# x and the last stage's weights loaded in 21 pieces behind the experts' stores

### Which function is being tuned?

```python
x = x + L0_ffn(einsum('bct,bcd->bdt', x, w0[cond0]))   # attention + mixture of experts
x = x + L1_ffn(einsum('bct,bcd->bdt', x, w1[cond1]))   # mixture of low-rank maps

# L0_ffn, second half: 32 experts, top 4 of each token, and one shared expert
g = einsum('th,ehi->tei', xf, weg); u = einsum('th,ehi->tei', xf, weu)
moe_y = einsum('tei,eih->th', silu(g) * u * cw[:, :, None], wed)
out = resid2 + moe_y + shared

# L1_ffn
h = relu(x @ W1 + b1); alpha = softmax(h @ W2 + b2)
out = sum_k alpha_k * (U_k @ (V_k @ x))
```

### What was edited?

Each load is split and issued behind its own store: eight pieces of x, four of U, four of V, two of W1, and b1, W2, b2, behind stores 3, 5, 7, ... 43. The semaphores' counts follow.

```diff
+LATER_L1 = KR // P + 2 * HC + HC + 3
...
+            x_tiles = x.rearrange("(i b) c t -> i (b c) t", b=BT)
+            later = [(x_again[:, i, :], x_tiles[i], ld_again) for i in range(NT)]
+            later += [(ut_sb[:, m, :], u_t[:, m, :], ld_l1) for m in range(KR // P)]
+            later += [(vt_sb[:, hc, n:n + KR // 2], v_t[:, hc, n:n + KR // 2], ld_l1)
+                      for hc in range(HC) for n in (0, KR // 2)]
+            later += [(w1_sb[:, hc, :], w1[:, hc, :], ld_l1) for hc in range(HC)]
+            later += [(b1_sb, b1, ld_l1), (w2_sb, w2, ld_l1), (b2_sb, b2.broadcast_to([P, NSUB]), ld_l1)]
+            assert len(later) == NT + LATER_L1
+            later_loads = {3 + 2 * j: load for j, load in enumerate(later)}
+
             for n in range(MOE_TILES):
                 store_y(n)
-                if n == 4:
-                    sp.dma_start(x_again, x.rearrange("(i b) c t -> (b c) i t", b=BT)).then_inc(ld_again, 16)
-                if n == 10:
-                    sp.dma_start(ut_sb, u_t).then_inc(ld_l1, 16)
-                if n == 14:
-                    sp.dma_start(vt_sb, v_t).then_inc(ld_l1, 16)
-                if n == 18:
-                    for dst, src in ((w1_sb, w1), (b1_sb, b1), (w2_sb, w2), (b2_sb, b2.broadcast_to([P, NSUB]))):
-                        sp.dma_start(dst, src).then_inc(ld_l1, 16)
+                if n in later_loads:
+                    dst, src, done = later_loads[n]
+                    sp.dma_start(dst, src).then_inc(done, 16)
...
-            act.wait_ge(ld_l1, 16 * 6)
+            act.wait_ge(ld_l1, 16 * LATER_L1)
...
-                dve.wait_ge(ld_again, 16)
+                dve.wait_ge(ld_again, 16 * NT)
```

More of the change, by code:

```diff
@@ L1141, in _ @@
             dve.wait_ge(shared_added, NT)
-            dve.wait_ge(ld_l1, 16 * 6)
+            dve.wait_ge(ld_l1, 16 * LATER_L1)
             combine(0)
@@ L1509, in _ @@
             down(NM - 1)
-            pe.wait_ge(ld_l1, 16 * 6)
+            pe.wait_ge(ld_l1, 16 * LATER_L1)
             pe.wait_ge(wbd_ready[1], 16 * BT)
```

### What did one profiled run look like?

How to read it: one execution, slowest core, us unless ns; L and a number is a source line. 1 busy time by engine, 2 the same in 40 slices (tenths; PEclk the granted TensorE clock), 3 DMA queues, 4 the chain that set the end, 5 groups by cost and what they waited for, 6 DMA issues and landing times.

```text
span 380.4 us, 7360 instructions
## 1 busy us (share of the span) xinstructions
PE 360.0 (95%) x2507; PEld 257.3 (68%) x2507; DVE 229.2 (60%) x680; ACT 141.4 (37%) x441; POOL 174.1 (46%) x161
## 2 busy tenths in 40 slices
PE   8979999999999999999985979999999998799996
PEld 3534445454545888888874968898888886478774
DVE  2357525977775875556774557837765444476652
ACT  0321110105025115151144757677777772133331
POOL 2004715877846003334336646447555503777500
PEclk9999999999999999999999999999999999999999
DMA  5792000000003999451003598876555651334400
GB/s 166 217 390 46 2 0 2 0 2 3 2 2 84 292 284 321 170 184 67 28 14 66 149 233 196 213 176 185 174 151 171 147 114 61 110 114 123 124 29 28
DMA packets 26707, 46.02 MB, mean 121 GB/s; under 512 B 6608, under 2 KB 21200, under 8 KB 25648
## 3 DMA queue, kind: packets, MB, share of 16 engines
q1 hardware_dynamic: 20288, 32.39, 25.9%
q0 software_dynamic: 4656, 12.72, 15.2%
q10 hardware_dynamic: 1728, 0.46, 0.6%
HBM read 34.93 MB, written 10.62 MB: 120 GB/s over the span
## 4 chain that ended last, share of the span: by engine, by line
PE 77%; DMA 12%; DVE 4%; POOL 2%; issue 2%; ACT 1%; SPq 0%; DVEq 0%; POOLq 0%; ACTq 0%
PE ps L1201 17%; PE ps L1294 15%; PE ps L1384 7%; PE ps L1425 6%; PE ps L1390 6%; DMA arena<-normed_tokens,src_i 5%; PE ps L1360 4%; PE ps L1231 4%; PE ps L1529 3%; PE ps L1567 3%; DMA arena<-wv 3%; PE ps L1276 2%; PE ps L1255 2%; POOL arena L544 2%; PE ps L1549 2%
## 5 line engine op out<-in xcount | busy, mean ns | idle before, releaser
L533 POOL DMA_INDIRECT arena<-normed_tokens,src_i x63 | 60.7, 964 | 46.3 <-PE ps L1360 34.8
L504 POOL TENSOR_TENSOR arena<-arena 128x1024 f32<-128x1024 f32 x20 | 47.1, 2357 | 57.0 <-DVEq L805 56.9
L1201 PE MATMUL ps<-xT,arena 128*128 128x512 f32 x160 | 70.9, 597 | 1.8 <-DMA arena<-wv 1.8
L1294 PE MATMUL ps<-arena 128*128 128x256 f32 x256 | 61.9, 387 | 0.0
L1201 PEld LDWEIGHTS ps<-xT,arena 128*128 128x128 f32 x160 | 29.7, 190 | 37.7 <-issue 34.3
L1294 PEld LDWEIGHTS ps<-arena 128*128 128x128 f32 x256 | 46.2, 190 | 5.7 <-issue 0.2
L897 DVE SCALAR_TENSOR_TENSOR arena<-arena,ps 128x128 f32<-128x128 f32 x71 | 20.4, 288 | 45.1 <-ACT arena L629 44.8
L621 ACT ACTIVATE arena<-ps,ln_sb 128x128 f32<-128x128 f32 x142 | 43.9, 365 | 9.4 <-PE ps L1360 8.9
L520 POOL TENSOR_SCALAR ring<-iota,rank_k,cst 128x128 f16<-128x128 f16 x28 | 21.8, 791 | 53.9 <-DVE rank_k L883 53.9
L544 POOL DMA_INDIRECT arena<-expert_out,slot_i x32 | 30.5, 953 | 24.8 <-DMA expert_out<-arena 15.4
L799 DVE TENSOR_TENSOR arena<-ps,cst 128x1024 f32<-128x1024 f32 x20 | 24.2, 1212 | 24.8 <-PE ps L1201 24.8
(11 more groups left out here) (173 smaller groups left out, 514.7 us busy)
## 6 DMA issues: line engine op xcount, KB each, us to landing
expert_out<-arena SPq DMA_DIRECT2D x63, 128.0 KB, 2.8
arena<-wed SPq DMA_DIRECT2D x2, 2048.0 KB, 10.9
arena<-x SPq DMA_DIRECT2D x2, 1024.0 KB, 7.5
arena<-wq SPq DMA_DIRECT2D x1, 2048.0 KB, 9.1
arena<-wo SPq DMA_DIRECT2D x1, 2048.0 KB, 15.3
arena<-weg SPq DMA_DIRECT2D x1, 2048.0 KB, 11.4
arena<-weu SPq DMA_DIRECT2D x1, 2048.0 KB, 17.5
arena<-weg SPq DMA_DIRECT2D x1, 1536.0 KB, 10.6
```

The costliest lines, as they stand in the source:

```text
L504: nc.gpsimd.tensor_tensor(dst, a, b, ALU.add).then_inc(rope_done, 1)
L533: pool.indirect_dma_start(out=xg[:, n % XB, :], out_offset=None, in_=xd, in_offset=bass.IndirectOffsetOnAxis(ap=src_i[:, n // E, n % E:n % ...
L1201: last = nc.tensor.matmul(slot(job)[:, e, :], w, xT[:, hc, c * CW:(c + 1) * CW], start=(hc == 0), stop=(hc == HC - 1))
L1294: last = nc.tensor.matmul(ps[:, B_WO[t % 2], 0:H], oT[:, h, i * P:(i + 1) * P], wo_sb[:, h, :], start=(h == 0), stop=(h == HQ - 1))
```

### How fast was the old version?

| | |
|---|---|
| time, median of 3 runs | 386.31 us (385.43 to 386.67) |
| profiled execution: its own time | 382.2 us |
| profiled execution: span | 380.4 us |
| TensorE busy | 360.0 us (95%) |
| VectorE busy | 229.2 us (60%) |
| ScalarE busy | 141.4 us (37%) |
| GpSimd busy | 174.1 us (46%) |
| DMA | 46.02 MB, mean 121 GB/s |
| granted TensorE clock | 1.0 |

### Did it help?

Change in run time: -0.64%.

| | before | after |
|---|---|---|
| time, median of 20 runs each | 385.39 us (383.44 to 389.63) | 382.84 us (380.91 to 387.05) |
| profiled execution: its own time | 382.2 us | 382.83 us |
| profiled execution: span | 380.4 us | 381.0 us |
| TensorE busy in the profile | 360.0 us | 361.6 us |

The ratio is 0.9936, with a 95% interval from 0.9914 to 0.9959: the kernel became 2.5 us faster. One of the twenty executions after was in a slow state, and the ratio is taken over the fast ones of both kernels. The median of before was 386.31 us from three runs and is 385.39 us from twenty.

The account below looks back on a forecast made before the run. TensorE was taken to set the pace, with late gathers costing 3.7 us between stores 4 and 18; most of that was to come off: 386.3 - 3.6 = 382.7 us, range 381.0 to 385.8.

Parts of the forecast that it names:

- One transfer of 1 MB makes the gathers late: Experts' tiles behind store 4: x's single transfer delays a gather to 8.16 us, beyond some 5 us of slack.
- 3.7 us are lost from store 4 to store 18, some tenths more to the weights behind it: Experts' loop: 14 tiles took 25.4 us where 21.7 us would do; weights behind store 18 may cost tenths more.
- The DMA share goes from 0.55 to about 0.70, a gather waits well under 1 us, inside its slack, and only some tenths remain: Loop with pieces: about 42 GB/s added to 160 GB/s; most of the 3.7 us comes off, some tenths remain.
- The prediction's picture: Loop after the change: DMA share about 0.70, gathers waiting well under 1 us, inside some 5 us of slack.
- 21 transfers could keep the gathers late over 40 tiles: Loop: 1 KB packets delay gathers over 40 tiles instead of 15, 0.15 us a tile, 6 us; slower had chance 0.07.
- The other side: Strongest case against a gain: 6 us of late gathers less 3.7 saved, 388.6 us; slower had chance 0.07.

### Why was the prediction right in direction and range and wrong in what the pieces leave behind?

**The main cause.** In the kernel before, the loads of x and of the last stage's weights made the experts' gathers late and TensorE wait: with nearly all their bytes taken away the kernel took 381.66 us beside 385.95, so they cost 4.3 us. Cut into pieces of at most 128 KB behind every second store, they cost less: 382.84 us beside 385.39, 2.5 us faster, ratio 0.9936 (0.9914 to 0.9959). x in pieces alone gave 0.9963 and the weights in pieces alone 0.9974, and the product is 0.9937; each interval is 0.3% wide to either side, so the shares of x and of the weights are rough.

**"One transfer of 1 MB makes the gathers late."** Right. In the trace of before the gather behind it took 8.16 us and TensorE was idle for 2.0 us between 220 and 230 us; in the trace of after it was idle for none in the same stretch. With the weights in pieces and x still whole, that gather took 9.45 us.

**"3.7 us are lost from store 4 to store 18, some tenths more to the weights behind it."** Near: 4.3 us by the medians, from taking nearly all bytes of the loads away.

**"The DMA share goes from 0.55 to about 0.70, a gather waits well under 1 us, inside its slack, and only some tenths remain."** This step failed. The base share was read at 280 to 290 us, beside overflow tiles that are full of tokens, and the pieces were placed beside the experts' tiles, which are mostly padding. The kernel before already had 0.90 to 0.91 there, from 220 to 250 us. Measured after the change were 0.86 at 220 to 230 us and 0.92 at 230 to 240 us, with gathers up to 8.25 us, and TensorE idle for 1.4 us and 0.8 us in the windows from 230 and 240 us, where before it was idle for 0.5 and 0.6 us. By the medians 2.5 us came back instead of 3.6, and (0.9936 - 0.9884) x 385.4 = 2.0 us stayed, an estimate from two ratios whose intervals overlap.

**Why the share was high there.** All padding lanes gather the same row of DRAM. With the loads taken away the DMA engines were still 0.90 busy at 146 GB/s beside those tiles and 0.53 at 160 GB/s beside the full ones. With each padding lane reading a row of its own, the same 12.72 MB on the gathers' queue took 11.9% of the engines' time instead of 15.2%, the kernel before took 381.66 us instead of 385.95, and the changed one 379.22 us, with TensorE never idle between 220 and 250 us. The prediction's picture is right for that last kernel only. It is also faster than the one without the loads (381.66 us), so the repeated row costs time of its own, some 2.4 us by medians of four executions each, an estimate. That the repeated row, and not the number of bytes or packets, is the cause is shown by these runs; what in the memory or the engines makes such reads slow is not.

The gathers and the loads stand on two queues, but share the engines. The Trainium skill says so in "DMA: Bandwidth & Descriptors", section "Issuing engines are not separate DMA queues": transfers end up on the same 16 engines whoever issues them, and interleave. By the Trainium skill, the same page, section "Queues, rings and completion order", each engine takes turns between its queues, a packet at a time. The traces agree that another queue is no protection: a gather took 8.16 us behind the load of x on the other queue, and as much as 8.25 us beside pieces of 128 KB where padding reads one row over and over. The turn-taking itself is in none of the runs' rows.

**"21 transfers could keep the gathers late over 40 tiles."** The other side, given 388.6 us, was half real: late gathers appeared on the chain as late as 259 us, where before the last long one began at 236.5 us, but the kernel as a whole became faster. The one at 259 us took 5.11 us and follows a pause of GpSimd, which had waited 2.8 us for the overflow tiles' sources, so the pieces may not be its only cause.

**The time.** 382.7 us was forecast and 382.84 measured, and that closeness is luck: the gain was 2.5 us and not 3.6, and the base, a median of three runs, stood 0.9 us above that of twenty, so the two errors nearly cancel.

**What stays open.** The traced execution of before took 382.2 us and all its timed ones more, and the two traces have nearly the same idle time of TensorE in the loop, 3.1 us before and 2.7 us after. So where a usual execution gains its 2.5 us was not seen. Part of the spread is the granted clock. It was 1.0 in both traces, but 0.82 to 0.85 between 200 and 210 us in the traces of the six kernels of the experiments. Of 17 further executions of the kernel before, the ten with a mean clock of 0.995 or more had a median of 385.2 us and the seven below it 387.2 us. For the changed kernel it was 17 with 382.7 us and three with 384.6 to 387.1 us. At like clocks the difference is still 2.4 us, though the two sets were not taken side by side; whether late gathers make the lower clock more frequent is not settled. With the weights' pieces moved beside the full tiles the ratio was 0.9935; whether their place matters by less than 0.35% is not settled either, nor whether x's pieces would do better there: VectorE needs x only at 270.8 us, 30 us behind the issue of its last piece.

### What carries over to other kernels?

Take the base load of the DMA engines from the very stretch where new transfers will stand, and look at the share beside the GB/s: a high share at a low rate says that the transfers there are slow by themselves. Where a gather is padded, give the padding lanes different rows; here one more cheap VectorE instruction for each of the two sets of sources brought 1.1%, by the medians more than the 0.6% of cutting up 2.3 MB of loads. Before splitting loads, look when each is first used, and place the pieces where the engines have room. Judge changes of half a per cent by medians, since one traced execution of each kernel can show the opposite.

### What was not expected of the hardware?

Reads of one row by many lanes of a gather are slow: in the kernel before, the ten microseconds with the last, empty tiles kept the DMA engines 0.71 busy at 137 GB/s, and 0.41 at 131 GB/s once the padding lanes read distinct rows. By the records of single packets between 304 and 308 us, a gather's packet of 4 KB took a median of 719 ns with the repeated row and 178 ns with distinct ones. This came with no load beside it, and neither the count of packets (4,656) nor their bytes changed. The effects of cutting the loads and of spreading the rows added up: 2.4 us for the pieces with distinct rows, 2.5 us without.
